# Attention scores on eight 32x64 tiles of TensorE, with plain queries and fewer key transfers

**Trace summary.** How to read it: one execution, slowest core, us unless ns; L and a number is a source line. 1 busy time by engine, 2 the same in 40 slices (tenths; PEclk the granted TensorE clock), 3 DMA queues, 4 the chain that set the end, 5 groups by cost and what they waited for, 6 DMA issues and landing times.

```text
span 246.7 us, 7179 instructions
## 1 busy us (share of the span) xinstructions
PE 222.3 (90%) x2602; PEld 191.4 (78%) x2602; DVE 173.0 (70%) x489; ACT 182.8 (74%) x365; POOL 147.8 (60%) x293
## 2 busy tenths in 40 slices
PE   1889999899999999999998999899999998958754
PEld 1677877787887988988896988788978986747554
DVE  1326496987796966868678797979976567685661
ACT  5627756957949849868696789689889877776991
POOL 7788008233054061051485199659998998988885
PEclk9999999999999999999999999999999999997999
DMA  5811111415100000000000000000000000000002
GB/s 162 243 35 32 47 32 32 137 27 154 27 21 3 24 22 24 26 4 0 3 0 22 25 0 4 1 3 4 0 3 21 4 0 23 25 0 1 21 24 64
DMA packets 16950, 8.01 MB, mean 32 GB/s; under 512 B 4500, under 2 KB 16660, under 8 KB 16916
## 3 DMA queue, kind: packets, MB, share of 16 engines
q1 hardware_dynamic: 15796, 7.06, 10.2%
q10 hardware_dynamic: 1120, 0.50, 0.7%
HBM read 4.40 MB, written 1.05 MB: 22 GB/s over the span
## 4 chain that ended last, share of the span: by engine, by line
PE 38%; POOL 27%; DVE 12%; issue 11%; ACT 7%; ACTq 2%; DMA 1%; POOLq 1%; DVEq 0%
PE bankS L1432 6%; PE bankM L1495 5%; PE bankO L1452 4%; PE bankS L1423 4%; DVE rowmax L653 3%; PE bankM L1464 3%; PE bankM L1580 3%; PE bankM L1547 3%; PE bankM L1529 2%; POOL conv L479 2%; POOL res L430 2%; POOL root L449 2%; POOL res L432 2%; DVE prob L657 2%; POOL xb L464 1%
## 5 line engine op out<-in xcount | busy, mean ns | idle before, releaser
L653 DVE TENSOR_REDUCE rowmax<-bankS 128x16 f32<-128x1024 f32 x32 | 38.9, 1215 | 9.0 <-PE bankS L1423 8.9
L1022 ACT ACTIVATE prob<-prob 128x1024 f32<-128x1024 f32 x32 | 33.5, 1055 | 14.9 <-DVE prob L657 14.7
L657 DVE TENSOR_TENSOR prob<-bankS,rowmax 128x1024 f32<-128x1024 f32 x32 | 39.2, 1224 | 1.1
L1029 ACT ACTIVATE probT<-bankS 128x1024 f32<-128x1024 f32 x32 | 31.8, 1019 | 4.6 <-PE bankS L1432 4.6
L1452 PEld LDWEIGHTS bankO<-vbd,probT 128*64 128x64 f32 x1024 | 31.3, 138 | 3.8 <-issue 3.7
L1432 PE MATMUL bankS<-const,prob 128*128 128x128 f32 x256 | 33.0, 274 | 0.6 <-ACT prob L1022 0.5
L1452 PE MATMUL bankO<-vbd,probT 128*64 128x18 f32 x1024 | 32.8, 211 | 0.1
L1432 PEld LDWEIGHTS bankS<-const,prob 128*128 128x128 f32 x256 | 28.6, 141 | 2.5 <-ACT prob L1022 2.0
L1580 PE MATMUL bankM<-wgu_sb,z4T 128*128 128x256 f32 x64 | 17.8, 409 | 3.3 <-DVE c L746 2.0
L425 POOL TENSOR_TENSOR res_S<-xn,rows 128x256 f32<-128x256 f32 x8 | 5.8, 726 | 21.2 <-DVE y_S L687 20.9
L449 POOL TENSOR_TENSOR root_C<-mv_C,const 128x2 f32<-128x2 f32 x8 | 5.6, 704 | 21.2 <-DVE mv_C L674 21.2
(11 more groups left out here) (157 smaller groups left out, 555.0 us busy)
## 6 DMA issues: line engine op xcount, KB each, us to landing
ka<-kT SPq DMA_DIRECT2D x120, 16.0 KB, 1.8
x_all<-x SPq DMA_DIRECT2D x8, 128.0 KB, 3.0
ctx_sb<-ctx SPq DMA_DIRECT2D x8, 128.0 KB, 3.4
out<-y_out SPq DMA_DIRECT2D x8, 128.0 KB, 1.8
rows<-rows_d SPq DMA_DIRECT2D x1, 640.0 KB, 4.5
w_sb<-w SPq DMA_DIRECT2D x2, 256.0 KB, 4.1
const<-const_d ACTq DMA_DIRECT2D x1, 136.0 KB, 2.7
ka<-kT ACTq DMA_DIRECT2D x8, 16.0 KB, 2.0
```

What stands on the lines that cost most here:

```text
L653: nc.vector.tensor_reduce(out=rowmax[:, b, :], in_=sc, op=ALU.max, axis=AX_X).then_inc(max_done, 1)
L657: nc.vector.tensor_tensor(prob[:, b, :].rearrange("p (h k) -> p h k", k=SEQ), sc, rowmax[:, b, :].rearrange("p (h k) -> p h k", k=1).broad ...
L1022: nc.scalar.activation(prob[:, n % 2, :], prob[:, n % 2, :], ACT.Exp).then_inc(exp_done, 1)
L1029: nc.scalar.activation(probT[:, n % 2, :], PAIR[n % 2][:].rearrange("p a c -> p (a c)"), ACT.Copy).then_inc(copied, 1)
```

**Timings so far.**

| What | Value |
|---|---|
| Median of 3 runs | 250.93 us (248.94 to 251.6) |
| Profiled execution: time, span of the records | 248.48 us, 246.7 us |
| Busy: TensorE, VectorE, ScalarE, GpSimd | 222.3, 173.0, 182.8, 147.8 us (90%, 70%, 74%, 60%) |
| TensorE busy from 20 to 215 us of the span, sum of five windows | 188.62 of 195 us |
| First and last start of a scores product | 19.8 and 182.2 us |
| First transposes, last copy of probabilities (start) | 25.1 and 194.1 us |
| TensorE's longest wait: the first product with `wz`, for its fill by ScalarE | 5.3 us |
| VectorE on one unit: row maximum, shift (means) | 1,215 and 1,224 ns |
| Granted TensorE clock, mean | 0.993 |

**Reference program.**

```python
def _mha(xq, xkv, wq, bq, wk, bk, wv, bv, wo, bo, mask):    # 16 heads of 8 features
    q = _linear(xq, wq, bq).reshape(b, sq, 16, 8).transpose(0, 2, 1, 3)
    k = _linear(xkv, wk, bk).reshape(b, sk, 16, 8).transpose(0, 2, 1, 3)
    v = _linear(xkv, wv, bv).reshape(b, sk, 16, 8).transpose(0, 2, 1, 3)
    scores = jnp.einsum('bhqd,bhkd->bhqk', q, k) / math.sqrt(8)
    scores = jnp.where(mask == 0, NEG, scores)
    attn = jax.nn.softmax(scores, axis=-1)
    out = jnp.einsum('bhqk,bhkd->bhqd', attn, v)
    return _linear(out.transpose(0, 2, 1, 3).reshape(b, sq, 128), wo, bo)

n = layernorm(x)
a = _layernorm(n + _mha(n, n, ..., mask_self), g1, b1)         # phase S
c = _layernorm(a + _mha(a, ctx, ..., mask_cross), g2, b2)      # phase C
x = x + _layernorm(c + ffn(c), g3, b3)
x = x + expert_mixture(layernorm(x)) + causal_conv(layernorm(x))
```

**Modification.** Scores of both units of a phase go out in one call, on tiles of 32 rows by 64 columns: four row blocks (four heads each), two sequences of a pair side by side, each row block in a bank of its own. They wait for the copy of unit n-1, thus for both bank pairs. Queries become one product with a permuted weight. Masks are laid out for the tiles; the self mask takes two products a tile. The keys of a group are spread by four DMAs where there were sixteen. Fills of `wz` go, one of the cross mask comes. The written order of every engine and the bank assignments (`SPARE`) are changed with it.

```diff
-        ka = sb("ka", [P, 2 + NB, 2, HR, P])
+        ka = sb("ka", [P, 2 + NB, HR, BATCH, SEQ])
...
             for h in heads:
-                for b in range(2):
-                    queue.dma_start(ka[HR * b + h:P:2 * HR, slots(g), rr, h, :],
-                                    kT[HALF * rr + h:HALF * rr + HALF:HR, g % 2, :, b, :]).then_inc(keys_in[g % NB][rr], 16)
+                queue.dma_start(ka[h:P:HR, slots(g), h].rearrange("r a b k -> r a (b k)"),
+                                kT[h:P:HR, g % 2]).then_inc(keys_in[g % NB], 16)
...
-                nc.vector.tensor_tensor(
-                    out=qz[ph][g % 2][:].rearrange("r u p b k -> r u p (b k)"),
...
+                nc.vector.tensor_scalar(qT[ph][:, g % 2], psum[:, 0:TOK], q_bias[:, i:i + 1], None, ALU.add).then_inc(q_ready[ph], 1)
...
-            def scores(ph, rr, g):
-                n, i = NUMBER[ph, g, rr], "SC".index(ph)
-                if n >= 2:
-                    pe.wait_ge(copied, n - 1)
...
+            def scores(ph, g):
+
+                n = NUMBER[ph, g, 0]
+                if n:
+                    pe.wait_ge(copied, n)
...
+                tiles = [(r, b) for r in range(ROWS) for b in range(2)]
...
+                def bank(r, b):
+                    return PAIR[r // 2][b * SEQ:(b + 1) * SEQ, r % 2]
+
+                if ph == "S":
+                    for j in range(2):
+                        for r, b in tiles:
+                            flat = pick["S"][rows_of(r)].rearrange("r j q -> r (j q)")
+                            mm(bank(r, b), flat[:, j * SEQ:(j + 1) * SEQ],
+                               neg["S"][rows_of(r), j].rearrange("r (u k) -> r u k", u=1).broadcast_to([TILE, PAIRS * HR, SEQ]),
+                               start=j == 0, stop=False)
+                else:
+                    for r, b in tiles:
+                        mm(bank(r, b), pick["C"][rows_of(r), b * SEQ:(b + 1) * SEQ],
+                           neg["C"][rows_of(r), PAIRS * g:PAIRS * g + PAIRS].rearrange("r p (u k) -> r p u k", u=1).broadcast_to([TILE, PAIRS, HR, SEQ]),
+                           start=True, stop=False)
+                pe.wait_ge(q_ready[ph], g + 1)
+                keys_landed(pe, g)
                 for p in range(PAIRS):
-                    for a in range(2):
-                        last = mm(PAIR[n % 2][:, a, p * TOK:(p + 1) * TOK].rearrange("m (h k) -> m h k", k=SEQ),
-                                  qz[ph][g % 2][halves[a], rr, p].rearrange("r b k -> r (b k)"), ka[halves[a], slot(ph, g), rr, :, p * SEQ:(p + 1) * SEQ],
+                    for r, b in tiles:
+                        at = 2 * p + b
+                        last = mm(bank(r, b)[:, p * TOK:(p + 1) * TOK].rearrange("m (h k) -> m h k", k=SEQ),
+                                  qT[ph][rows_of(r), g % 2, at * SEQ:(at + 1) * SEQ], ka[rows_of(r), slot(ph, g), :, at, :],
                                   start=False, stop=p == 1)
-                last.then_inc(scores_done, 1)
+                        if p == 1 and b == 1 and r % 2:
+                            last.then_inc(scores_done, 1)
...
-                for rr in range(2):
-                    for b in range(2):
-                        last = mm(dst[:, rr, :, b, :], wz[:, "SC".index(ph), b, rr * P:(rr + 1) * P], src[:, :, b, :],
-                                  start=True, stop=True)
-                last.then_inc(q_done[ph], 1)
+                mm(spare("q" + ph, g)[:, 0:TOK], wp["q" + ph][:], src, start=True, stop=True).then_inc(q_done[ph], 1)
```

More of the change, by code:

```diff
@@ L68, in program @@
                 w[ph][n] = sb(f"w{n}_{ph}", [P, P])
-        wp = {n: sb(f"wp_{n}", [P, P]) for n in ("id", "kS", "kC")}
-        wz = sb("wz", [P, 2, 2, 2 * P])
+        wp = {n: sb(f"wp_{n}", [P, P]) for n in ("id", "kS", "kC", "qS", "qC")}
         w1_sb = sb("w1_sb", [P, FF * P])
@@ L78, in program @@
         cols = sb("cols", [P, len(COLS)])
-        k_bias = sb("k_bias", [P, 2])
-        q_bias = {ph: sb(f"q_bias_{ph}", [P, 2, 2, SEQ]) for ph in "SC"}
+        k_bias, q_bias = sb("k_bias", [P, 2]), sb("q_bias", [P, 2])
         cb_col = sb("cb_col", [P, 1])
@@ L172, in program @@
         pool_step, pool_res = sem("pool_step"), sem("pool_res")
-        keys_zero, weights_zero, values_zero, taps_zero = (sem(f"{n}_zero") for n in ("keys", "weights", "values", "taps"))
+        keys_zero, picks_zero, values_zero, taps_zero = (sem(f"{n}_zero") for n in ("keys", "picks", "values", "taps"))
         wp_ready, wp_kC_ready, wp_qC_ready, wd_ready = sem("wp_r"), sem("wp_kC_r"), sem("wp_qC_r"), sem("wd_r")
-        bias_done, bias_ready, mask_zero = sem("bias_ps"), sem("bias_r"), sem("mask_zero")
+        bias_done, bias_ready = sem("bias_ps"), sem("bias_r")
         mask_ready = {ph: sem(f"mask_r_{ph}") for ph in "SC"}
@@ L185, in program @@
         q_done, q_ready, kT_ready = both("q_ps"), both("q_r"), both("kT_r")
-        keys_in = [[sem(f"keys{i}_{rr}") for rr in range(2)] for i in range(NB)]
+        keys_in = [sem(f"keys{i}") for i in range(NB)]
         k_done, v_done, v_ready = sem("k_ps"), sem("v_ps"), sem("v_r")
@@ L270, in before, with keys_landed, spread @@
             return ENDS[last], last_g + 1
-        def keys_landed(engine, g, rr):
-            engine.wait_ge(keys_in[g % NB][rr], 128 * (g // NB + 1))
-        def spread(queue, g, rr, heads):
+        def keys_landed(engine, g):
+            engine.wait_ge(keys_in[g % NB], 64 * (g // NB + 1))
+        def spread(queue, g, heads):
             queue.wait_ge(kT_ready["C"], g + 1)
@@ L318, in load_cross_mask @@
             def load_cross_mask():
[L319 to L320 removed]
+                sp.wait_ge(picks_zero, 1)
+                for r in range(0, P, TILE):
+                    sp.dma_start(msk_c[r:r + 2], mask_cross.rearrange("(n b) i j k -> (b i j) n k", b=2)).then_inc(mask_c_loaded, 16)
             sp.dma_start(x_all[:, 0], x_g[0]).then_inc(x_first, 16)
@@ L336, in _ @@
             load_tokens(1)
-            load_rows()
-            load_cross_mask()
             load_tokens(2)
             load_tokens(3)
+            load_cross_mask()
+            load_outputs()
             load_tokens(4)
[L342 to L348, removed]
+            spread_keys(0)
+            load_rows()
+            load_mix()
             load_tokens(5)
             load_tokens(6)
+            spread_keys(1)
+            load_ffn()
             load_tokens(7)
[L352 to L363, removed]
+            spread_keys(2)
+            spread_keys(3)
+            spread_keys(4)
+            spread_keys(5)
+            spread_keys(6)
+            spread_keys(7)
             store(0)
@@ L516, in _ @@
             zero_keys(2)
-            scales("pre", 3)
+            residual_biases()
             clear_values(2)
+            residual_self(0)
             residual_self(1)
             zero_keys(3)
-            residual_self(2)
+            scales("pre", 3)
             scales("pre", 4)
+            scales("pre", 5)
+            scales("pre", 6)
+            scales("pre", 7)
             roots("S", 0)
             shifts("S", 0)
+            residual_self(2)
             clear_values(3)
-            residual("C", "S", row("g1"), res1_b[:], 0)
@@ L527, in _ @@
             roots("S", 1)
             shifts("S", 1)
-            scales("pre", 5)
-            scales("pre", 6)
+            plus_bias(0)
             residual_self(3)
+            residual("C", "S", row("g1"), res1_b[:], 0)
             residual_self(4)
             roots("S", 2)
-            residual("C", "S", row("g1"), res1_b[:], 1)
[L535 to L540, removed]
+            plus_bias(1)
@@ L541, in _ @@
+            roots("C", 0)
+            shifts("C", 0)
+            shifts("S", 2)
+            roots("S", 3)
+            shifts("S", 3)
+            residual("C", "S", row("g1"), res1_b[:], 1)
+            residual_self(5)
             residual("C", "S", row("g1"), res1_b[:], 2)
-            scales("pre", 7)
-            shifts("S", 3)
             roots("C", 1)
             shifts("C", 1)
+            residual_self(6)
+            residual("3", "C", row("g2"), res2_b[:], 0)
+            clear_taps()
@@ L546, in _ @@
             roots("S", 4)
-            residual("3", "C", row("g2"), res2_b[:], 0)
+            roots("C", 2)
+            roots("3", 0)
             shifts("S", 4)
-            residual_self(5)
-            roots("3", 0)
-            roots("C", 2)
             shifts("3", 0)
+            residual("3", "C", row("g2"), res2_b[:], 1)
+            shifts("C", 2)
             layer_output(0)
+            roots("S", 5)
+            shifts("S", 5)
             scales("4", 0)
-            residual("3", "C", row("g2"), res2_b[:], 1)
@@ L570, in _ @@
-            residual("3", "C", row("g2"), res2_b[:], 2)
-            roots("S", 6)
-            add_taps(0)
-            layer_output(1)
-            roots("3", 2)
-            residual("3", "C", row("g2"), res2_b[:], 3)
-            shifts("3", 2)
```

(267 more changed lines are left out.)

528 lines of the change are left out of this document (245 added, 283 removed), and 34 rows, old and new, of the table SPARE.

**Outcome.** The edit saved 2.8% of the run time.

The changed kernel takes 242.72 us (median; 241.4 to 243.23) against 250.36 us for the kernel before in the same comparison: ratio 0.972, 95% interval 0.9676 to 0.9764. It is faster, by less than forecast.

The account below looks back on a forecast made before the run. The prediction took TensorE to bound the kernel from 20 to 215 us; savings of 8 us for attention, 3 for the start and 2 for the tail made 13 of about 24, giving 238 us, range 226 to 250.

Parts of the forecast that it names:

- TensorE as the bound where the change acts: From 20 to 215 us TensorE is busy for 188.62 of 195 us, no other engine near that; work taken shortens the span.
- The work saved per phase: Scores and masks of a phase fall from about 2.2 to 1.2 us, 16 us over 16 phases; queries save 5 us.
- The estimate of 1.2 us: TensorE's time for the scores and masks of one phase on eight tiles after the change.
- its own floor: A phase's 24 or 32 score and mask instructions at 32 ns each take at least 0.8 to 1.0 us.
- the 2.2 us before: TensorE's time for the scores and masks of a phase's two units in the kernel before, about 2.2 us.
- The joint release as what comes back: Bank pairs no longer released singly; loop near 9.7 us against about 10.9 us a phase today, allowing at most 1.2 us gain.
- VectorE's other work: VectorE's work outside the loop eats into the 1.2 us a phase; at the worst a phase takes 11.5 us, kernel near 257.
- 8 us for attention: Saving counted for the attention phases, where the loop allows at most 1.2 us a phase.
- 3 for the start: Saving of 3 us at start-up, where the wait for the zero-filled weights mostly goes.
- 2 for the tail: Saving of 2 us counted for the tail of the kernel.
- the 5.3 us wait for the zero-filled weights: TensorE's start-up wait of 5.3 us, forecast to mostly go, saving some 3 us.
- Fewer key transfers: Fewer key DMAs were forecast to remove little that TensorE waits for; no size given.

**Why the prediction came out as it did.**

The forecast was 238 us, within 226 to 250, and faster; measured were 242.72 us against 250.36, ratio 0.972 (0.9676 to 0.9764). Direction and range held; the gain, forecast as 13 us, was 7.6.

**The main cause.** The kernel is faster because TensorE, which sets the pace from the fifth attention phase on, has less to do in each phase, and because the written order was made anew for the shorter products. Neither half does it alone. The new products in the old order took 257.17 us, 2.6% more than before; the old products in the new order took 270.39 us, 8.5% more; both together 242.72. In phases 5 to 16 TensorE was busy 10.90 us a phase before and 10.09 after, and the phase went from 11.17 to 10.71 us. Putting 14.7 us of products with the values back into the changed kernel brought it to 251.19 us, and the gain was gone. The run of the old products tests the new order only in part, as it also brings the sixteen key DMAs back: 17.4 of its 20.2 us in the trace were lost ahead of phase 5. In phases 5 to 16 it took 11.65 us a phase, so there too the order alone gained nothing.

**TensorE as the bound where the change acts: right.** With the new order the phase time follows TensorE's busy time: 10.09 us busy gave 10.71, 10.82 (products put back) gave 11.35, 11.27 (old products) gave 11.65. In the old order it does not: 9.78 us busy gave 11.43, since TensorE stood 1.65 us a phase before exponentials and copies that the old order no longer had work to cover.

**The work saved per phase: right in size, by errors that cancelled, and then partly lost.** Forecast were 1.0 us less for the scores of a phase, 16 us in all, and 5 us for the queries. Counting for each record only the time that it adds to TensorE's busy time, scores and masks went from 37.5 to 22.1 us over the whole trace and the queries from 16.1 to 9.7: 15.5 and 6.4 us less. The working behind it was off: a float32 product leaves two records, so a phase has 40 or 48 records, not 24 or 32, and each tile passes four records of 256 columns, which take 1.04 us, not 0.52. The estimate of 1.2 us stood above its own floor and the 2.2 us before were a little low too (measured 1.38 and 2.34), so the difference came out, which is luck.

What the forecast left out is that the rest of TensorE's work would not stay as it was. With eight records at the start that went too (1.8 us), 23.7 us were taken, but TensorE's busy time fell by 14.0: the other records, the same in number, took 9.7 us more. A part of that is the clock: the changed kernel ran 16.0 us of TensorE's busy time at the lower clock and the kernel before 3.4 us. The 32 records of a group's value projections took 1.91 us at the lower clock (at 51.94 us) and 0.97 at the upper (at 92.84), so an estimate of the clock's part is half of the 12.6 us more, 6.3 us. The cause of the rest is not shown.

**The joint release as what comes back: right as a loop, and it made the first phases longer.** The scores of a phase now wait until the copies have freed both bank pairs (the joint release). The forecast took the loop of scores, two units on VectorE, exponential, transposes and copy as a bound near 9.7 us. From one phase's first row maximum to the next, the shortest steps of the changed kernel are 9.55, 9.57 and 9.58 us, where the kernel before has steps of 8.31 and 8.60. A phase in the timeline, 9.57 us from its masks to those of the next, which wait for the copy:

```profile
107.55 0.42 PE L1393 MATMUL bankS<-neg_c,pick_C 32*64 32x512 bf16 x8
107.79 1.04 PE L1401 MATMUL bankS<-ka,qT_C 32*64 32x256 f32 x32
...
108.90 1.23 DVE L639 TENSOR_REDUCE rowmax<-bankS 128x16 f32<-128x1024 f32 x1 [2.42 <-PE bankS L1401]
...
112.55 1.23 DVE L643 TENSOR_TENSOR prob<-bankS,rowmax 128x1024 f32<-128x1024 f32 x1
...
113.81 1.06 ACT L992 ACTIVATE prob<-prob 128x1024 f32<-128x1024 f32 x1 [1.05 <-DVE prob L643]
...
114.92 1.09 PE L1411 MATMUL bankS<-const,prob 128*128 128x128 f32 x8 [0.29 <-ACT prob L992]
...
116.05 1.02 ACT L999 ACTIVATE probT<-bankS 128x1024 f32<-128x1024 f32 x1 [0.27 <-PE bankS L1411]
...
117.12 0.16 PEld L1388 LDWEIGHTS bankS<-neg_s,pick_S 32*64 32x64 bf16 x16 [0.27 <-ACT probT L999]
```

The release costs most in phases 1 to 5. With both pairs released together these took 41.59 us against 39.07 with one at a time in the kernel before, both at the upper clock; 40.61 against 38.41 in the changed kernel; 43.46 against 41.26 with the new products in the old order. The last two pairs differ in their clocks too, but all three say 2.2 to 2.5 us, more than the 1.54 us by which the change made these phases longer. On the whole kernel the joint release alone cost 3.7 us (254.01 us, ratio 1.016). Releasing the units one by one in the changed kernel gave 243.25 us, no gain, since four tiles at a time take longer than eight. What the forecast had wrong here is what stretches the mean phase beyond the loop, to 10.71 us in phases 5 to 16. It named VectorE's other work. The runs show TensorE's: it is busy for 94% of that stretch, and 0.74 us more of its work a phase made the phase 0.64 us longer.

**The split of the sum.** Forecast: 8 us for attention, 3 for the start, 2 for the tail. Measured from trace to trace: 3.48 for the attention phases, 2.81 for the start, 0.49 lost in the tail. The 8 us for attention are 0.5 us for each of sixteen phases; phases 5 to 16 gained 0.46 each (5.02 us). The term was mis-sized because the gain did not come in all sixteen: phases 1 to 5 lost 1.54 us, for which the 2.2 us of the joint release there are enough.

The tail, what follows the start of the last phase's first row maximum, has next to no scores, so shorter scores could not shorten it; only the new order could. What held it back is, by the traces, the clock. TensorE was at the lower clock there for 10.2 us in the changed kernel, and for 3.4 in the kernel before. With the new order and the old products, where the clock stayed up until the last 1.2 us, the same stretch took 61.41 us instead of 64.42. The products at the lower clock stand in the chain of work that ended last. A group of four records of one kind, at the upper clock and then at the lower:

```profile
200.60 0.87 PE bankM L1554 x4
...
220.14 2.09 PE bankM L1554 x4
```

No run changed the clock alone, so this stays an explanation from traces.

The start came out in size for a wrong reason. The forecast had the 5.3 us wait for the zero-filled weights go. It stayed, now for the permuted identity, and in both traces the weight load just ahead waits as long for the transfer of `cols` (until 5.31 us before, 5.23 after):

```profile
PE bankO L1367 <- ACT wp_id L959: 5.3, 1, 5.3
```

What moved the first scores from 19.58 to 16.34 us is mainly the order in which TensorE comes to them. Its timeline after, then before:

```profile
12.27 1.19 PE L1471 MATMUL bankM<-xeT,wp_qS 128*128 128x256 f32 x2 [0.98 <-issue]
...
13.39 1.12 PE L1484 MATMUL bankM<-wv_S,xeT 128*64 128x64 f32 x16
...
16.34 0.79 PE L1388 MATMUL bankS<-neg_s,pick_S 32*64 32x512 bf16 x16
```

```profile
13.12 2.05 PE L1495 MATMUL bankM<-xeT,wz 128*128 128x128 f32 x8 [0.73 <-issue]
...
14.96 1.06 PE L1483 MATMUL bankM<-xeT,wp_kS 128*128 128x256 f32 x2
...
18.55 0.63 PE L1510 MATMUL bankM<-wv_S,xeT 128*64 128x64 f32 x16
...
19.58 0.39 PE L1417 MATMUL bankS<-neg_s,pick_S 64*128 64x512 bf16 x2
```

The queries of the first group are shorter (1.19 for 2.05 us), and the keys and values of the second group, which stood ahead of the first scores, now follow them.

**Fewer key transfers: called of little use, which holds only for the old order.** With sixteen DMAs a group and the old products in the new order, SyncE issued for 11.70 us on one group, and TensorE waited 6.0 us for keys in the first 77 us.

What stays open: which share of the gain is the tiles' and which the queries', as no run has one of them alone; what the order is worth without the sixteen key transfers in its way; and what the lower clock costs, as no run isolates it.

**What to carry to other kernels.**

Where every engine works through a written order, a shorter instruction is worth little until the order is made for it: the work that used to lie between a product and the next wait no longer covers that wait. Judge such a change with the order rewritten, and test the two halves apart by running each with the other's old half, with an eye on what else such a swap brings along, here the sixteen key transfers. Before counting freed time of the bounding engine as gain, look whether what stands behind it in the order can start earlier; here 14.0 us of TensorE work became 5.8 us of span.

**What the hardware showed that was not expected.**

What a call of scores takes went by the records on one tile, not by their number in all. Four score records of 256 columns stand on each tile in every layout, and at the upper clock they took 1.03 us as 8 records on two 64x128 tiles (before), 1.03 us as 16 records on four 32x64 tiles (one half of a phase with the release split, at 56.35 us of that trace) and 1.04 us as 32 records on eight. So the scores became cheaper because both units of a phase now share one such stretch.

After each call of scores the weight loads of the next product stood for 0.38 us or more, in most cases without a releaser. The weight loads in the timeline after:

```profile
97.60 0.80 PEld L1401 LDWEIGHTS bankS<-ka,qT_S 32*64 32x64 f32 x32
98.78 0.73 PEld L1521 LDWEIGHTS bankM<-x2T,w_sb 128*128 128x128 f32 x4 [0.38 <-issue]
```

The Trainium skill says in "TensorEngine Tiling (Array Packing)", Key Properties, that a change of tiling mode drains TensorE; the 0.38 us agrees. The kernel before shows 0.33 us after its 64x128 scores, so this price is hardly new.

TensorE's clock fell more often in the changed kernel, to a mean of 0.965 from 0.993. Less work for TensorE does not explain it by itself: the new products in the old order left it the least busy time of all, 202.2 us, at a mean clock of 0.992. In the kernel after, the granted clock fell to the lower level, 1.2 GHz, around 51 to 54 us, around 82 to 85 us and from 218 to 228 us. Windows around the last of these (TensorE busy first, clock third from the end):

```profile
212.00:215.00 3.00, 1.90 (x9) 1.34 (x8) 2.08 (x13) 1.71 (x5) 2.59 (x9) 1.00 0.00 0
215.00:218.00 3.00, 1.20 (x9) 1.02 (x10) 2.10 (x12) 2.19 (x6) 2.76 (x6) 1.00 0.01 3
218.00:221.00 3.00, 2.48 (x11) 2.10 (x10) 1.60 (x8) 2.83 (x10) 2.84 (x5) 0.52 0.00 0
221.00:224.00 3.00, 2.46 (x7) 1.60 (x7) 2.33 (x13) 1.75 (x5) 2.61 (x4) 0.50 0.16 46
...
227.00:230.00 3.00, 2.63 (x14) 1.99 (x12) 0.90 (x7) 2.15 (x6) 2.49 (x3) 0.78 0.02 5
```

TensorE had been busy for 3.10 of 6 us before it fell. The kernel before has one short fall there, 0.88 and 0.55 in the windows from 221 to 227 us. One run of the changed kernel had a mean clock of 0.979 instead of 0.965 and took 241.4 us, 1.3 less than the median, but its trace was not kept, so which of the three falls it was spared is not known.
